# State pairs on partition halves and a new order of work in a two-direction Mamba scan

### What does this kernel compute?

```python
zxbcdt = x @ in_proj
z, xbc, dt = jnp.split(zxbcdt, [D_INNER, D_INNER + CONV_DIM], axis=-1)
conv = sum((xp[:, i:i + l, :] * conv_w[:, i] for i in range(K))) + conv_b
xbc = jax.nn.silu(conv)
xh, Bm, Cm = jnp.split(xbc, [D_INNER, D_INNER + D_STATE], axis=-1)
...
Y_diag = jnp.einsum('bcln,bcsn,bchls,bcshp->bclhp', Cc, Bc, Lmat, xc)
decay_st = jnp.exp(Acs[:, :, -1:, :] - Acs)
states = jnp.einsum('bcln,bclh,bclhp->bchpn', Bc, decay_st, xc)
...
    new = st + carry * dec[:, :, None, None]
...
Y_off = jnp.einsum('bcln,bchpn,bclh->bclhp', Cc, prev, jnp.exp(Acs))
...
yg = y.reshape(b, l, D_INNER) * jax.nn.silu(z)
yn = yg * jax.lax.rsqrt(jnp.mean(yg * yg, -1, keepdims=True) + EPS) * norm_w
return yn @ out_proj
```

### Which lines change?

B, C and the state of sequences 0 and 1 lie on partitions 0 to 63, those of sequences 2 and 3 on partitions 64 to 127. The matmuls that read them alternate between the two halves, `from_state` and `states` become one stage each, the transpose of B takes two sequences at once, the sum of the new state goes through bank B, and B times C goes to banks C and D. The lists of all engines are reordered: `at(0)` is the item that comes, `at(1)`, `at(2)` and `at(3)` those one, two and three half-steps behind. Waits and counts follow.

```diff
+        step["etot"] = s.sb("etot", [P, 2, NCH, B * NH // 2])
...
+                ("acc", [P, XB, B, CH]), ("th", [P, XB, B, CH]), ("xs", [P, 2, B, CH]), ("bs", [P, H2, CH]),
+                ("cs", [P, H2, CH]), ("L", [P, B, NH, CH]), ("xdt", [P, B, NH, HD]), ("xdd", [P, B, NH, HD]),
+                ("bt", [P, B, DS]), ("state", [P, H2, DI]), ("stmp", [P, H2, DI]), ("zs", [P, B, DI]),
...
                 def decayed_state(it, d, t, S):
-                    S["st"].before(pool, it, 2)
+                    S["st"].before(pool, it, 1)
...
-                                       st["etot"][0:DS, d, it, :].unsqueeze(2).broadcast_to((DS, B * NH, HD)),
+                                       st["etot"][:, d, it, :].unsqueeze(2).broadcast_to((P, H2 * NH, HD)),
...
+                def half(at):
+                    run(copy_in, at(0))
+                    run(gates, at(2), 0)
+                    run(halo, at(1))
+                    run(gates, at(2), 1)
+                    run(norms, at(2))
+                    run(into_state, at(1), 0)
+                    run(decayed_state, at(1))
+                    run(add_total, at(3))
+                    run(into_state, at(1), 1)
...
                 def b_times_c(it, d, t, S):
-                    S["silu"].now(pe, it, 4)
+                    S["silu"].now(pe, it, 6)
                     S["evac"].now(pe, it, 6)
...
+                    for j in range(H2):
+                        for k in range(2):
+                            rows = slice(DS * k, DS * (k + 1))
+                            mm = pe.matmul(t["CD"[k]][:, j * P:(j + 1) * P], t["bs"][rows, j, :], t["cs"][rows, j, :],
+                                           start=True, stop=True, skip_group_check=True)
...
                 def turn_b(it, d, t, S):
...
+                    S["xd"].now(pe, it, 1)
+                    for j in range(H2):
+                        mm = pe.transpose(t["B"][:, j * P:(j + 1) * P], t["bs"][:, j, :], ident[:])
...
+                def from_state(it, d, t, S):
...
+                    S["st"].before(pe, it, 1)
+                    S["xd"].now(pe, it, 2)
+                    S["bt"].now(pe, it, 1)
+                    for j in range(H2):
+                        for k in range(2):
+                            rows = slice(DS * k, DS * (k + 1))
+                            mm = pe.matmul(t["BA"[k]][:, j * DI:(j + 1) * DI], t["cs"][rows, j, :], t["state"][rows, j, :],
+                                           start=True, stop=True, skip_group_check=True)
...
                 def from_chunk(it, d, t, S, k):
 
-                    S["w"].now(pe, it, 4)
-                    if k == 1:
-                        S["bt"].now(pe, it, 1)
+                    S["w"].now(pe, it, 2 * k + 2)
...
+                def states(it, d, t, S):
...
+                    S["y"].now(pe, it, 1)
+                    S["xdd"].now(pe, it, 2)
+                    for j in range(H2):
+                        for k in range(2):
+                            b = H2 * k + j
+                            mm = pe.matmul(t["B"][DS * k:DS * (k + 1), j * DI:(j + 1) * DI], t["bt"][:, b, :],
+                                           t["xdd"][:, b].rearrange("p h e -> p (h e)"), start=True, stop=True,
+                                           skip_group_check=True)
...
+                def half(at):
+                    run(decay, at(1), 1)
+                    run(states, at(2))
+                    run(gate, at(1), 1)
+                    run(project, at(0), (0,))
+                    run(turn_x, at(1), 0)
+                    run(project, at(0), (1,))
+                    run(turn_x, at(1), 1)
+                    run(turn_b, at(1))
+                    run(b_times_c, at(1))
+                    run(turn_back, at(2), 0)
+                    run(from_state, at(1))
+                    run(from_chunk, at(1), 0)
+                    run(turn_back, at(2), 1)
+                    run(project, at(0), (2,))
+                    run(decay, at(0), 0)
+                    run(project_out, at(2))
+                    run(from_chunk, at(1), 1)
+                    run(gate, at(0), 0)
...
+                def half(at):
+                    run(tanhs, at(1), 2)
+                    run(squares, at(2), 0)
+                    run(z_tanh, at(1), 0)
+                    run(decays, at(1), 2)
+                    run(squares, at(2), 1)
+                    run(z_tanh, at(1), 1)
+                    run(decays, at(1), 3)
+                    run(norms, at(2))
+                    run(b_tokens, at(1))
+                    run(raws, at(0), (0,))
+                    run(turned, at(2), 0)
+                    run(raws, at(0), (1,))
+                    run(tanhs, at(0), 0)
+                    run(turned, at(2), 1)
+                    run(raws, at(0), (2,))
+                    run(decays, at(0), 0)
+                    run(decays, at(0), 1)
+                    run(tanhs, at(0), 1)
+                    run(result, at(2))
...
                 def silus(it, d, t, S, n):
...
+                        for k in range(2):
+                            bs = slice(H2 * k, H2 * (k + 1))
+                            v.scalar_tensor_tensor(t[("bs", "cs")[n - 2]][DS * k:DS * (k + 1)], t["th"][p, 2, bs], 1.0,
+                                                   t["acc"][p, 2, bs], ALU.add, ALU.mult).then_inc(S["silu"].sem, 1)
...
+                def states(it, d, t, S):
                     S["stmp"].now(v, it, 1)
+                    S["yomm"].now(v, it, 1)
+                    S["stmm"].now(v, it, 1)
+                    v.tensor_tensor(t["state"][:].rearrange("p b n -> p (b n)"), t["stmp"][:].rearrange("p b n -> p (b n)"),
+                                    t["B"][:], ALU.add).then_inc(S["st"].sem, 1)
+
+                def half(at):
+                    run(taps, at(1), (2,))
+                    run(decayed, at(2), 1)
+                    run(add_chunk, at(2), 1)
+                    run(silus, at(1), 1)
+                    run(z_silu, at(1), 0)
+                    run(silus, at(1), 2)
+                    run(states, at(2))
+                    run(silus, at(1), 3)
+                    run(z_silu, at(1), 1)
+                    run(steps, at(1), 0)
+                    run(steps, at(1), 1)
+                    run(weights, at(1), 0)
+                    run(weights, at(1), 1)
+                    run(taps, at(0), (0,))
+                    run(decayed, at(1), 0)
+                    run(weights, at(1), 2)
+                    run(weights, at(1), 3)
+                    run(add_chunk, at(1), 0)
+                    run(taps, at(0), (1,))
+                    run(silus, at(0), 0)
```

More of the change, by code:

```diff
@@ L822, in mamba @@
     with s.stack:
-        step = {n: s.sb(n, [P, 2, NCH, B * NH]) for n in ("dt", "nacs", "eacs", "dec", "etot")}
+        step = {n: s.sb(n, [P, 2, NCH, B * NH]) for n in ("dt", "nacs", "eacs", "dec")}
+        step["etot"] = s.sb("etot", [P, 2, NCH, B * NH // 2])
         step["rows"] = s.sb("rows", [4 * B * NH, T], F32R)
@@ L922, in _ @@
                                            scale=-1.0).then_inc(sum_exp, 1)
-                        dst = (st["eacs"][:, d].rearrange("p c n -> p (c n)"), st["dec"][:, d].rearrange("p c n -> p (c n)"),
-                               st["etot"][:, d].rearrange("p c n -> p (c n)"))[k]
-                        act.activation(dst, pc[:, n % 5, :], ACT.Exp).then_inc(sum_exp, 1)
+                        if k < 2:
+                            dst = (st["eacs"], st["dec"])[k][:, d].rearrange("p c n -> p (c n)")
+                            act.activation(dst, pc[:, n % 5, :], ACT.Exp).then_inc(sum_exp, 1)
+                        else:
+                            half = B * NH // 2
+                            for side in range(2):
+                                ps = slice(HALF * side, HALF * (side + 1))
+                                act.activation(st["etot"][ps, d], pc[ps, n % 5, :].rearrange("p (c n) -> p c n", n=B * NH)
+                                               [:, :, half * side:half * (side + 1)], ACT.Exp).then_inc(sum_exp, 1)
                 for r in range(NCH // 4):
@@ L978, in mamba_scan @@
     H2 = B // 2
[L979 to L981 removed]
+    PER = dict(xin=16, rin=32, xc=2, halo=1, proj=3, evac=6, zmm=2, thz=2, zs=2, lmm=2, lexp=16, taps=9, th=3, silu=6,
+               gmm=1, w=4, xtmm=2, btmm=1, bt=1, xd=2, xdd=2, yomm=1, ydmm=2, y=2, yadd=2, gate=2, stmm=1, stmp=1,
+               st=1, sq=4, rs1=1, rs=1, yn=4, ytmm=2, yta=2, omm=1, ob=1, taken=1)
     FROM = dict(scalar="evac thz lexp th bt sq yn yta ob", vector="taps zs silu w xd y yadd st",
@@ L1024, in credits, with run, fixed @@
                     t["sig"][n].credit(eng)
-        def run(stage, at, *more):
-            it, d = at
-            stage(it, d, D[d], D[d]["sig"], *more)
+        def run(stage, item, *more):
+            if item is not None:
+                it, d = item
+                stage(it, d, D[d], D[d]["sig"], *more)
```

(115 more changed lines are left out.)

36 lines of the change are left out of this document (3 added, 33 removed).

### What does the profiler show before the change?

The page is one execution under the profiler, slowest core; times in us unless marked ns, Lnnn a source line. Parts: engine busy times, 40 slices in busy tenths (PEclk is TensorE's granted clock), DMA queues, the critical chain, the costliest instruction groups (busy, mean ns, idle before and its releaser), DMA issues. The chain is left out here.

```text
span 5065.2 us, 110981 instructions
## 1 busy us (share of the span) xinstructions
PE 4444.8 (88%) x41925; PEld 3132.1 (62%) x42108; DVE 2789.9 (55%) x4102; ACT 2247.2 (44%) x4890; POOL 1067.5 (21%) x966
## 2 busy tenths in 40 slices
PE   7999967888878699999999998608999999999979
PEld 6777732222225477777777774305887888878855
DVE  2111055765522588888888884504655555555634
ACT  1111012555541477777777774203544454444520
POOL 2110011112000455555555552000000000000000
PEclk9999966999987899999999998658989897988979
DMA  1000011111123111111111112494323333322368
GB/s 52 29 33 17 10 43 43 44 40 51 51 85 134 30 28 26 28 28 25 28 28 27 27 26 92 154 159 167 96 70 86 76 87 77 83 74 75 86 143 236
DMA packets 347856, 341.05 MB, mean 67 GB/s; under 512 B 161840, under 2 KB 297136, under 8 KB 336624
## 3 DMA queue, kind: packets, MB, share of 16 engines
q1 hardware_dynamic: 291472, 238.87, 17.0%
q0 software_dynamic: 46272, 72.10, 7.5%
q10 hardware_dynamic: 9792, 25.17, 1.3%
HBM read 200.17 MB, written 131.60 MB: 65 GB/s over the span
## 5 line engine op out<-in xcount | busy, mean ns | idle before, releaser
L2155 DVE COPY cv_gm<-cv_pf 128x512 f32<-128x512 f32 x1024 | 667.0, 686 | 430.4 <-PE cv_pf L2075 429.4
L2191 ACT ACTIVATE cv_gm<-cv_pf 128x512 f32<-128x512 f32 x1024 | 565.3, 597 | 518.5 <-PE cv_pf L2075 517.3
L2075 PE MATMUL cv_pf<-cv_ph,st_mt 64*128 64x128 f32 x8192 | 638.4, 301 | 40.9 <-issue 40.7
L2075 PEld LDWEIGHTS cv_pf<-cv_ph,st_mt 64*128 64x128 f32 x8192 | 564.3, 210 | 160.9 <-issue 97.1
L2096 PE MATMUL cv_py<-cv_gm,cv_ux 128*32 128x128 f32 x16384 | 626.1, 300 | 2.1 <-ACT cv_gm L2191 1.0
L1461 DVE SCALAR_TENSOR_TENSOR mm_acc<-mm_raw,mm_cw,mm_acc 128x512 f32<-128x512 f32 x576 | 488.4, 891 | 75.9 <-ACT mm_acc L1366 71.1
L2096 PEld LDWEIGHTS cv_py<-cv_gm,cv_ux 128*32 128x32 f32 x16384 | 465.4, 119 | 52.4 <-issue 4.9
L690 ACT ACTIVATE att_e<-att_sc 128x512 f32<-128x512 f32 (+1 forms) x576 | 303.9, 559 | 336.0 <-PE att_sc L577 180.7
L770 DVE TENSOR_REDUCE att_mp<-att_pu 128x1 f32<-128x512 f32 (+2 forms) x576 | 344.4, 640 | 168.3 <-PE att_pu L664 81.8
L2036 POOL DMA_DIRECT2D y_prod<-cv_yp x64 | 56.8, 887 | 1484.0 <-DVE cv_yp L2163 1484.0
L664 PE MATMUL att_pu<-att_ks,att_qs 128*128 128x512 bf16 (+3 forms) x541 | 220.9, 419 | 70.8 <-DVE att_mp L770 59.4
(11 more groups left out here) (265 smaller groups left out, 7994.8 us busy)
## 6 DMA issues: line engine op xcount, KB each, us to landing
y_prod<-cv_yp POOLq DMA_DIRECT2D x64, 512.0 KB, 4.3
cv_yr<-y_prod SPq DMA_DIRECT2D x256, 128.0 KB, 3.3
ln_x<-tokens SPq DMA_DIRECT2D x16, 1024.0 KB, 13.5
hn<-ln_x SPq DMA_DIRECT2D x16, 1024.0 KB, 3.9
mm_xin<-hn SPq DMA_DIRECT2D x64, 256.0 KB, 3.2
tokens<-mm_ob POOLq DMA_DIRECT2D x64, 256.0 KB, 4.5
u<-dft_uo SPq DMA_DIRECT2D x16, 1024.0 KB, 5.4
cv_u<-u SPq DMA_DIRECT2D x128, 128.0 KB, 3.0
```

Source lines behind the costliest of these rows:

```text
L2075: mm = pe.matmul(pf[:, n % 2, r, x * P:(x + 1) * P], mt[rows, par, half, 4 * n + x, :], ph[rows, k, par * P:(par + 1) * P], start=True, st ...
L2155: copy(gm[:, unit % 2, :, e0:e0 + 4], pf[:, n % 2, side].rearrange("p (x n) -> p n x", x=4)).then_inc(ready, 1)
L2191: evicting(act, lambda dst, src: act.activation(dst, src, ACT.Copy), 0)
```

### How long did it take before?

| | value |
|---|---|
| time, median of 3 runs | 5016.96 us (5010.68 to 5064.54) |
| the profiled execution's own time | 5066.82 us |
| its span | 5065.2 us |
| PE busy over the span | 4444.8 us (88%) |
| DVE | 2789.9 us (55%) |
| ACT | 2247.2 us (44%) |
| POOL | 1067.5 us (21%) |

### What was predicted before the run?

PE was taken to bound the scan at 20.7 of 21.6 us a half-step; afterwards DVE's 18.4 us plus gaps give 19.3 us. 64 half-steps save 147 us, less a few for filling: 5017 - 145 = 4872 us, range 4825 to 4930.

### What happened to the run time?

Slower: a run takes 3.1% more time than it did.

| | before | after |
|---|---|---|
| time, median | 5022.91 us (5010.68 to 5064.54) | 5211.13 us (5195.08 to 5225.65) |
| ratio, 95% interval | | 1.0307 [1.0256, 1.0359] |
| span of the profiled execution | 5065.2 us | 5203.1 us |
| PE, DVE busy in all | 4444.8, 2789.9 us | 4375.1, 2956.1 us |

What follows compares the result with a forecast made beforehand.

Steps and rivals of the forecast that it cites:

- What bounded the kernel: In the scan before the change, PE busy 20.7 us (96%) of a 21.6 us half-step, DVE close behind at 18.9 us.
- What the pairs take from PE: Products with and into the state and B times C overlap in pairs; their 5.5 us halves, PE's work falls to about 18 us.
- VectorE's 18.4 us: DVE's half-step work: 18.9 us, less one state sum of 0.68 us, plus 0.1 to 0.2 us for splitting B and C.
- The gap of 0.8 to 1.0 us: Unhidden waiting per half-step: about half a microsecond at B times C, waiting for zs, and 0.3 to 0.5 us elsewhere.
- the forecast of 19.3 us: Half-step length after the change, with DVE as the bound at about 18.4 us plus the waits not hidden.
- The way to the other side: DVE waits for the chain before the state products, or pairs don't overlap: 22.2 us a half-step; slower by over 1%: 0.02.
- The price of the other side: Kernel time of 5055 us, from a 22.2 us half-step, if DVE waits for the chain or the pairs don't overlap.

### Why was the prediction wrong?

The main cause of the measured 3.1% is the new order of the lists: it puts three of VectorE's taps (a tap is one multiply-add of the convolution, with two tensors in SBUF) beside three GpSimd instructions in every half-step, and the two engines hold each other up. In the half-step looked at, the three taps take 5.34 us instead of 2.32. With the work of those GpSimd instructions cut down, all else in place, the kernel took 0.9875 of the time before, where the whole change takes 1.0307. With only the taps moved behind three VectorE stages that read PSUM, it took 1.0043. Pairs with the old lists took 0.9968, so the layout isn't to blame.

**What bounded the kernel: right.** The prediction said that PE filled 96% of a half-step of 21.6 us, with VectorE behind it at 18.9 us. The starts of the 64 copies of the result, one in each half-step, give 21.68 us.

**What the pairs take from PE: right in kind, somewhat too large.** It said that the products on partition halves would run two at a time and PE's work would fall from 20.7 to about 18 us. With pairs, the old lists and the copy of the transposed B made early, PE was busy for 94.4% of 19.79 us, 18.7 us: 2.1 us came off where 2.7 were forecast. The starts show that the pairs overlap: in the trace after, the products of B times C into banks C and D start within 0.01 us of each other.

```profile
2699.65 0.37 PE L1242 MATMUL mm_C<-mm_cs,mm_bs 64*128 64x128 f32 x1
2699.66 0.37 PE L1242 MATMUL mm_D<-mm_cs,mm_bs 64*128 64x128 f32 x1
```

**VectorE's 18.4 us: the step that failed.** The prediction took VectorE's old busy time, took off one state sum and added 0.1 to 0.2 us for the split of B and C into four instructions. With the pairs and the old lists VectorE was busy for 18.35 us, but partly by luck: the split cost 0.3 us and the taps took 0.5 us less. With the new lists it was 21.38 us. A VectorE time was carried into another order as if it were a property of the instruction. It isn't for those with two inputs in SBUF. These are the taps before and after, over the whole scan (busy us, mean ns), and the shortest, median and longest tap before:

```profile
L1461 DVE SCALAR_TENSOR_TENSOR mm_acc<-mm_raw,mm_cw,mm_acc 128x512 f32<-128x512 f32 x576 | 488.4, 891 | 75.9 <-ACT mm_acc L1366 71.1
L1443 DVE SCALAR_TENSOR_TENSOR mm_acc<-mm_raw,mm_cw,mm_acc 128x512 f32<-128x512 f32 x576 | 648.4, 1126 | 57.1 <-ACT mm_acc L1355 32.9
L1461 DVE SCALAR_TENSOR_TENSOR mm_acc<-mm_raw,mm_cw,mm_acc x576: 732/740/2384, 1700.3 to 3068.5; 128x512 f32<-128x512 f32 x192
```

160 us in 64 half-steps are 2.5 us of taps a half-step. The four instructions of B and C cost another 0.7 us over the two of before, two of them beside GpSimd's gate product. The trace before already told of it: the median tap took 0.74 us and the longest 2.38. The taps were busy for 488.4 / 64 = 7.6 us a half-step, where nine at the pace of three in 2.32 us would need 7.0, so that the old order paid about 0.7 us, by this estimate. The prediction never laid the new GpSimd list beside the new VectorE list.

**The gap of 0.8 to 1.0 us: too small and at another place.** It looked for the wait at B times C. That wait was 0.15 us. VectorE stood 1.11 and 0.97 us for the two transposes of x (0.78 and 0.73 in the mean over the scan), which follow on PE a projection that waits for the new state, while the granted clock had fallen to 0.57 behind PE's own waits. With the state summed one stage earlier the waits fell to 0.24 us together, and the half-step by 1.3 us, 0.9 of it waiting. The whole change takes 23.66 us a half-step: the forecast of 19.3 us was missed by 3.0 us of VectorE's work and 1.4 us of waits.

**The way to the other side: not the one that came.** The prediction feared the chain of gate, squares, norm and scaling ahead of the products with the state, or pairs that don't overlap. In the trace after, the turning back starts right behind B times C, and the pairs overlap. The price of the other side, 5055 us, was too low as well: the whole change took 5211.13 us.

What the pairs alone are worth showed only when a wait was taken out of the old lists: the copy of the transposed B stood last in ScalarE's list and held PE for 1.1 us a half-step. With that one stage earlier the pairs brought 0.9758 of the time (interval 0.9675 to 0.9842), not far from the 4872 us that were forecast for the whole change: 0.9758 x 5022.91 = 4901 us.

One thing stays open. Of the seven kernels timed against the one before, all but the one at 0.9758 lie 0.3 to 0.8% above what the scans in their traces explain. With both moves made, the taps later and the state earlier, the scan was 17 us shorter than before, which would give 0.997, and the ratio was 1.0043. The traced execution of that kernel was the fastest of its ten, and the traced one of the kernel before, at 5066.82 us, was slower than the four timed beside the whole change, so the traces may not stand for the medians; nothing in the runs says where the rest lies.

### What carries over to other kernels?

Before an order of work is changed, lay VectorE's instructions with two SBUF inputs beside GpSimd's list. Here such a meeting cost up to the sum of both (5.34 us beside three instructions; 3.20 beside one, where the sum would be 3.59), while instructions with an input in PSUM kept their 0.6 to 0.7 us. A mean well above the minimum of one group of equal instructions (0.89 against 0.73 us for the taps before) is a sign that the present order may already pay. When a bound engine is relieved and the time stays, look for the stage that ends another engine's list and that the relieved engine waits for; moving ScalarE's copy of the transposed B was worth 2% here (0.9968 to 0.9758).

### What did the runs show of the hardware?

Where three taps of VectorE met three GpSimd instructions, all with their tensors in SBUF, the stretch was the sum of their parts: 5.26 us by the parts, 5.34 us measured. Beside a single GpSimd product it stayed short of the sum, 3.20 against 3.59 us. And TensorE paid for waiting twice: after waits of 1.26 and 1.03 us its granted clock fell to 0.57 for the next three us, and three instructions took 1.57 us instead of 0.94. With the state summed earlier the wait of 1.03 us was gone, and the granted clock over 400 us of the scan rose from 0.95 to 1.00. The Trainium skill, in "SBUF — State Buffer", section "🔬 SBUF: two separate sides", calls the pair of ports that VectorE and GpSimd share an exclusive lock and not a split of bandwidth. The sum of 5.26 us agrees; the 3.20 us are less than full turns would take.
